# Batches 10 to 14 of an attention and expert kernel: two pieces of the placing work, two row scatters and one value product take other places

## The diff under test

`factors(0)` runs in step 10 and not 11. `place_first(0)`, five operations on 112x144 elements, runs in step 12 between the two halves of the maxima and not at the end of step 11. In step 13 GpSimd issues seven scatters ahead of the first rotary addition and not eight, none ahead of the second, one ahead of the third; the two of batch 7 go behind all three, beside those of batch 8. The value product of step 14 stands ahead of the first `turn_probs` and not behind the second.

```diff
-            SOONER = (3, 7)
+            SOONER = (3, 6)
...
                             if b == RANK_STEP + 3 and m == 2:
                                 scatter_first(l, *SOONER)
-                            if b == RANK_STEP + 3 and m > 2:
-                                scatter_row(0, SOONER[1], m - 3)
+                                scatter_row(0, SOONER[1], 0)
+                            if b == RANK_STEP + 3 and m == 4:
+                                scatter_row(0, SOONER[1], 1)
                             add_rotated(l, g + 1, m)
...
                         pe.wait_ge(a_exp, l * 32 + 2 * b + 1)
                         if not odd:
-                            if more:
-                                values(l, g, 0)
+                            values(l, g, 0)
...
                     else:
-                        values(l, g, 0)
                         for T in range(2):
                             turn_tile(T, T, 1, 1, T * KD * SLOT)
...
                         if l and b + LEAD < B:
                             rows_in(step, l, b + LEAD)
+                        if b == RANK_STEP + 2:
+                            place_first(0)
                         if b == MID_STEP:
                             gates(0)
...
                     scale_probs(b, 1)
-                    if b == RANK_STEP + 1:
+                    if b == RANK_STEP:
                         factors(0)
...
                         tiles_of_first()
-                    if b == RANK_STEP + 1:
-                        place_first(0)
```

## The computation

```python
def _attention(x, wq, wk, wv, wo, cos, sin, causal_bias):
    q = q * c + _rot_half(q) * sn
    k = k * c + _rot_half(k) * sn
    ...
    scores = jnp.einsum('bhqd,bhkd->bhqk', q, k) / jnp.sqrt(jnp.asarray(HD, x.dtype))
    scores = scores + causal_bias
    attn = jax.nn.softmax(scores, axis=-1)
    out = jnp.einsum('bhqk,bhkd->bhqd', attn, v)
    ...
def _moe(x, wr, wg, wu, wd):
    probs = jax.nn.softmax(x @ wr, axis=-1)
    topv, topi = jax.lax.top_k(probs, K)
    ...
    for e in range(E):
        h = jax.nn.silu(x @ wg[e]) * (x @ wu[e])
        out = out + comb[..., e:e + 1] * (h @ wd[e])
for l in range(L):          # L = 4, H = 256, 16 heads, 4 key heads, 8 experts
    x = jnp.clip(x + _attention(_rms(x, ln1_w[l]), ...), -100.0, 100.0)
    x = jnp.clip(x + _moe(_rms(x, ln2_w[l]), ...), -100.0, 100.0)
```

## Baseline

| | before |
|---|---|
| time, median of three | 1902.63 us |
| time of the profiled execution | 1900.45 us |
| its span in the trace | 1898.6 us |
| PE busy | 1837.9 us, 97% |
| DVE busy | 1287.8 us, 68% |
| ACT busy | 949.0 us, 50% |
| POOL busy | 544.8 us, 29% |
| chain that ended last, by engine | PE 70%, DVE 12%, ACT 10%, issue 3%, POOL 3%, DMA 1% |
| POOL row scatters (L622) | 128, 998 ns each |
| POOL rotary additions (L591) | 128, 1143 ns each |

### Its profile

The page is one execution under the profiler, slowest core; times in us unless marked ns, Lnnn a source line. Parts: engine busy times, 40 slices in busy tenths (PEclk is TensorE's granted clock), DMA queues, the critical chain, the costliest instruction groups (busy, mean ns, idle before and its releaser), DMA issues.

```text
span 1898.6 us, 36659 instructions
## 1 busy us (share of the span) xinstructions
PE 1837.9 (97%) x10612; PEld 1357.9 (72%) x10613; DVE 1287.8 (68%) x3173; ACT 949.0 (50%) x3625; POOL 544.8 (29%) x721
## 2 busy tenths in 40 slices
PE   7999999999999999999999999999999999999995
PEld 5887888666667888766667888765667888765663
DVE  4677778754477878764466888764466888865456
ACT  4647776622226776732235777642224777652221
POOL 4752113440022332540032332531032332520014
PEclk9999999999999999999999999999999999999998
DMA  6423220256653330245563340236663431135666
GB/s 167 127 71 106 101 100 7 83 136 145 151 150 96 124 115 7 84 121 144 146 157 84 120 136 19 85 85 150 146 166 85 135 115 44 43 91 148 147 166 170
DMA packets 255292, 212.37 MB, mean 112 GB/s; under 512 B 145826, under 2 KB 226420, under 8 KB 255028
## 3 DMA queue, kind: packets, MB, share of 16 engines
q1 hardware_dynamic: 240808, 174.74, 33.6%
q0 software_dynamic: 13952, 35.33, 6.4%
q10 hardware_dynamic: 380, 0.38, 0.1%
HBM read 137.32 MB, written 73.05 MB: 111 GB/s over the span
## 4 chain that ended last, share of the span: by engine, by line
PE 70%; DVE 12%; ACT 10%; issue 3%; POOL 3%; DMA 1%; SPq 1%; POOLq 0%; DVEq 0%; ACTq 0%
PE ps L929 23%; PE ps L955 12%; ACT parena L1273 9%; PE ps L815 7%; PE ps L895 5%; PE ps L871 3%; PE ps L860 3%; PE ps L845 3%; PE ps L823 3%; DVE rmax L1622 2%; DVE rope L1602 2%; PE ps L797 2%; POOL qk L591 2%; DVE rope L1606 2%; PE ps L923 2%
## 5 line engine op out<-in xcount | busy, mean ns | idle before, releaser
L929 PE MATMUL ps<-arena,xeT 128*128 x1120 | 509.6, 593 | 0.0
L1273 ACT ACTIVATE parena<-ps,nmax 112x112 f32<-112x112 f32 x1024 | 345.4, 388 | 115.9 <-DVE nmax L1623 115.9
L929 PEld LDWEIGHTS ps<-arena,xeT 128*128 128x128 f32 x1120 | 210.2, 190 | 193.6 <-issue 187.5
L591 POOL TENSOR_TENSOR qk<-qk,rope 128x448 f32<-128x448 f32 x128 | 146.3, 1143 | 547.0 <-DVE rope L1606 546.7
L1322 ACT ACTIVATE parena<-ps,er 128x512 f32<-128x512 f32 x140 | 96.2, 687 | 382.8 <-PE ps L929 378.1
L815 PE MATMUL ps<-xnT,wqk_s 128*128 128x224 f32 x1280 | 273.5, 357 | 0.0
L570 POOL DMA_INDIRECT y_in<-sorted_y,pos x114 | 111.3, 976 | 499.3 <-DMA sorted_y<-tarena 396.8
L1273 ACT ACTIVATION_READ_ACCUMULATOR parena<-ps,nmax 112x1 f32 x1024 | 247.0, 241 | 0.0
L895 PE MATMUL ps<-wo_s,oT 128*112 128x256 f32 x1024 | 237.9, 385 | 1.3 <-issue 1.3
L815 PEld LDWEIGHTS ps<-xnT,wqk_s 128*128 128x128 f32 x1280 | 233.5, 191 | 3.1
L1898 DVE SCALAR_TENSOR_TENSOR parena<-parena,ps 128x512 f32<-128x512 f32 x140 | 96.1, 686 | 184.8 <-ACT parena L1322 184.8
(11 more groups left out here) (207 smaller groups left out, 2790.9 us busy)
## 6 DMA issues: line engine op xcount, KB each, us to landing
sorted_y<-tarena SPq DMA_DIRECT2D x140, 128.0 KB
xe<-sorted_x SPq DMA_DIRECT2D x132, 130.0 KB, 2.4
arena<-in_L_ffn_wg_dram SPq DMA_DIRECT2D x32, 512.0 KB, 3.7
arena<-in_L_ffn_wu_dram SPq DMA_DIRECT2D x32, 512.0 KB, 4.6
arena<-in_L_ffn_wd_dram SPq DMA_DIRECT2D x32, 512.0 KB, 5.6
hid_d<-tarena SPq DMA_DIRECT2D x240, 64.0 KB
tarena<-hid_d SPq DMA_DIRECT2D x60, 256.0 KB, 2.8
hid_d<-parena SPq DMA_DIRECT2D x240, 64.0 KB
```

What stands on the lines that cost most here:

```text
L591: pool.tensor_tensor(q, q, rope[m % 2][:, :], ALU.add).then_inc(g_rope, 1)
L929: last = pe.matmul(ps[:, bank, :], xeT[u][:, k, :], w[:, bass.ds(e * 1024 + k * 512, 512)], start=(k == 0), stop=(k == KD - 1))
L1273: last = act.activation(prob[:, n, :], ps[0:S, bank, h * S:h * S + S], ACT.Exp, bias=nmax[:, b % 2, n:n + 1], scale=SCALE, accum_out=rsum[ ...
```

## Forecast, written ahead of the run

In attention steps 11 to 14 TensorE waits for the other engines, so DVE, ACT and POOL links set the end. About 0.4 to 0.5 us in each of four layers, 1.9 us, gave 1900.7 us, range 1896.3 to 1903.4.

## Timing with the edit

Run time went up by 0.87%.

The changed kernel takes 1918.62 us (median of 7 runs, 1916.22 to 1922.45), the kernel before 1902.92 us in runs beside it: slower by 15.7 us between the medians. The ratio of the means, 1919.35 and 1902.88 us, is 1.0087, 95% interval 1.0075 to 1.0098.

What follows compares the result with a forecast made beforehand.

Steps and rivals of the forecast that it cites:

- Step 12: Attention step 12: exponentials start 2 us sooner, most not kept; factors(0) leaving a full DVE stretch gives about 0.5 us a layer.
- Step 13: Attention step 13: fewer scatters ahead of the additions let DVE's last rotation, and step 14's exponentials, end over 1 us sooner.
- The value product in PE's idle time: Step 14: it fills TensorE's 1.22 us wait at 791.92; up to there 2.0 to 2.3 us a layer won.
- The tiles: First tiles' load: last scatter 0.4 us later, tiles at about 794.1 and 794.5, TensorE stalls; some 0.4 of 2.2 us kept.
- What a stalled turn costs: Turn of the first tiles: TensorE, there at about 792, stalls, second half of probabilities queued behind; some 0.4 us kept.
- The way to slower: Last scatter slips 1.5 us rather than 0.4, the stalled turn starts 0.7 us later in each layer: 1905.4 us.

## Review

### Why the prediction was wrong

It said 1900.7 us, with 1896.3 to 1903.4 as its range; the kernel took 1918.62 us. The main cause is the granted clock of TensorE: in each layer TensorE idled for 2.9 to 3.0 us in step 14, waiting for the first two expert tiles that it has to turn, and its granted clock then fell to 0.50 for 6.8 us (10.2 us in layer 1). That stretched the way from this turn to the next maxima from 5.07 us to 9.43, 8.49, 8.19 and 8.38 us, 14.2 us in four layers. With matmuls that compute nothing put into that idle time the clock stayed at 1.00 there, the way was 5.07 to 5.48 us, and the kernel took 1906.22 us. The single times below are of the second layer. In the changed kernel this layer is already 5.94 us later at step 11, most of it lost in the layer ahead; this is taken off where two times are compared.

- **Step 12** (the placing work in two parts, maxima 2 us sooner, 0.5 us a layer kept). Right. The maxima came 2.0 us sooner in all four layers, and at step 13 there were 0.35 to 0.46 us left. That the rest is kept because of `factors(0)` was not tried by itself.
- **Step 13** (last rotation over 1 us sooner, with the exponentials of step 14). Right. It ended at 790.29 us where 791.51 would have been the old place (785.57 and 5.94), 1.2 us sooner, and the maxima of step 14 began 1.1 to 1.3 us sooner in the four layers.
- **The value product in PE's idle time** (together 2.0 to 2.3 us won up to there). Right, and a little more than that. The 1.22 us of waiting were gone, and PE was done ahead of the turn at 798.17 us, 2.4 us sooner than the turn's old place at 800.61 (794.67 and 5.94).
- **The tiles** (last scatter 0.4 us later, the tiles at 794.1 and 794.5 us, TensorE stalls, but the turn is still sooner than before). The mechanism was right and the size was not. The last scatter began 1.27 us later (796.17 against 788.96 and 5.94), so the stalled turn began 0.5 to 0.6 us later than before in its layer, and not 0.6 us sooner. The 0.4 us were an estimate without a working. In fact the first six scatters, up to the addition behind them, took 0.66 us longer (767.57 to 776.11 against 761.98 to 769.86), as single scatters ran up to 1.50 us, and the group behind it had long ones too (1.46 us). The queue then waited 0.57 us for the third rotation. About half of the delay does not come from the new order of the scatters: with the old order put back and the rest of the change kept, the last scatter was still 0.58 us later than before, with the same long scatters.
- **What a stalled turn costs.** This is the step that failed. The way to slower was named almost as it came, a last scatter 1.5 us late and a turn 0.7 us late, but priced at the 0.7 us alone, 1905.4 us; nothing was put in for slower work behind the wait. The durations of the trace before were measured at a granted clock of 1.00. Behind the wait of 3 us the clock was 0.50, and the weighing of the values, for one, took 3.26 us in place of 1.72.

The sum, measured: four late turns, 0.57, 0.56, 0.54 and 0.49 us, are 2.2 us; the stretched ways behind them are 14.2 us; together 16.4 us. The two profiled executions are 16.9 us apart (1917.32 and 1900.45), the medians 15.7. The remaining difference comes from small shifts elsewhere that were not followed up. Not all of the 14.2 us is the clock: where TensorE stalls before these tiles at full clock, it also waits for the second one inside the turn, and the way measured 5.4 to 5.6 us in place of 5.07. Where waits nearly alike were followed by full clock in two layers and by half clock in two, the clock alone made 3.2 us in a layer.

Two more runs show which edits are needed. With the old order of the scatters alone put back, the wait was at most 0.23 us, the clock stayed at 1.00 in the stretch, and the kernel took 1901.15 us against 1901.94 before: the other edits gain nothing measurable, as TensorE arrives sooner and then stands before the same load. With the value product alone put back, the wait was about 1.5 us, the clock fell in two layers of four, and the kernel took 1909.64 us. So the late scatters and the early arrival of TensorE made the wait together.

The Trainium skill, "TensorE: Matmul & The Clock Gate", Part 1, states that the clock gate lets through half the pulses while TensorE is idle, at 1.2 GHz, and that activity releases it to 2.4 GHz. The traces here agree on the two levels: 0.50 behind the wait, 1.00 again at 809 us after TensorE had been busy, and 1.00 in this stretch once the wait was filled. The fall did not always come within the idle time: in the third layer it came 1.9 us after TensorE had started again. By that rule, the price of a wait is its length and the slow work behind it.

### What to carry to other kernels

When a change makes TensorE arrive sooner at something that another engine or a DMA delivers later, add the two and look at the idle time that results: here 2.4 us sooner and 0.6 us later made a wait of 3.0 us, and the way behind it grew by 3.1 to 4.4 us a layer, mostly by the half clock, more than all that the change could win. Look at the chain that delivers (scatter, landing, load, landing) before shortening the one that consumes, and keep independent work right ahead of the consumer. A busy time of PE that grows with the same instructions says that the clock is to be looked at, stretch by stretch.

### What was not expected of the hardware

- The clock also fell behind waits that were far shorter than 3 us. With the value product of step 14 put back to its old place, each layer had a wait of 1.21 us and, about 3 us behind it, a second one. Behind second waits of 1.53 and 1.59 us the clock fell, behind 1.46 and 1.48 us it stayed. With the turn of the tiles moved behind the second half of the probabilities, layers 1 and 2 had the same wait of 1.06 us, and it fell in layer 1 alone. So waits that are nearly alike can end either way, and the time of one kernel spreads: 1905.89 to 1913.41 us with the value product put back, 1897.89 to 1907.32 us with the turn moved, against 1899.49 to 1903.21 us where the wait was 0.2 us.
- A row scatter on GpSimd, 0.94 us mostly, took up to 1.50 us. The same long ones stand in the kernel with the old order of the scatters put back, so they do not come from that order. Of what else was changed, only the VectorE order lies ahead of them in a layer; what in it slows them was not tried.
